# Weights as the stationary operand of a routed FFN, hidden activations left untransposed, and expert results accumulated into the output by DMA

### Which function is being tuned?

```python
# attention, on xn = layernorm(x)
k_proj = einsum('bkd,qd->bkq', ctx, W_k) + b_k
scores = einsum('bqd,bkd->bqk', xn, k_proj) + log(cell_mask) + log(seq_mask)[:, None, :]
x = x + einsum('bqd,od->bqo', softmax(scores) @ ctx, W_o) + b_o
# FFN, on xf = layernorm(x)
xn = layernorm(xf) * ln_scale + ln_bias
probs = softmax(xn @ gate_w.T)                 # 8 experts
tk_probs, tk_idx = top_k(probs, 2); tk_probs /= sum(tk_probs) + EPS
w = sum over the two of tk_probs * onehot(tk_idx)
out = swiglu(xf, sWg, sWu, sWd)                # silu(x@wg) * (x@wu) @ wd
for e in range(8):
    out = out + w[:, e:e+1] * swiglu(xf, Wg[e], Wu[e], Wd[e])
x = x + out
```

### Which lines change?

- Gate and up products: the weights are now the stationary operand, a 128 x 128 block at a time (48 matmuls of 128 columns a tile in place of 12 of 512), so h comes out with its inner dimension on partitions, as the down product needs it. The DMA transpose of h is gone, h has two buffers, and the down product runs two slots later instead of three. In 31 tiles the 48 blocks are addressed from a register.
- All 16 shared tiles come first, then the 39 expert tiles; routing steps and weight splits are spread anew over slots 0 to 22.
- x after attention is stored to the output early; each shared tile's result is added to it by a plain accumulating DMA, each expert tile's by an indirect accumulating DMA, which waits for the one before it. Rows are weighted at the eviction, by a per-slot weight that VectorE and 64 further small matmuls work out. The DRAM buffer, its reload, the additions and the last store are gone.
- In attention the cell mask's penalty is added in PSUM by one more bfloat16 matmul per half (ScalarE makes the operand) instead of two passes on GpSimd; GpSimd splits six weight chunks instead of four.

```diff
-ORDER = ([("s", s) for s in range(10)] + [("e", 0), ("s", 10), ("e", 1), ("s", 11)]
-         + [("e", i) for i in range(2, ET)] + [("s", s) for s in range(12, T)])
+ORDER = [("s", s) for s in range(T)] + [("e", i) for i in range(ET)]
...
-LAG = 3
+LAG = 2
...
+            def gate_up_by_weights(n, x, w, between):
                 q = n % 3
+                def products_of(dst, at, last):
+                    for j in range(IC):
+                        for c in range(DC):
+                            cols = slice(at + c * I + j * P, at + c * I + (j + 1) * P)
+                            for m, (part, a) in enumerate(((0, 0), (0, 1), (1, 0))):
+                                i = pe.matmul(dst[:, j * P:(j + 1) * P], w[:, part, cols], x[:, a, c, :],
+                                              start=(c == 0 and m == 0), stop=(c == DC - 1 and m == 2))
+                    i.then_inc(last, 1)
                 at_least(pe, act_ready, n - 2)
-                three(bank[2 * q][:, :], [(xh(c), xl(c), w[:, :, c * I:(c + 1) * I]) for c in range(DC)], g_done)
+                products_of(bank[2 * q], 0, g_done)
                 between()
                 at_least(pe, h_ready, n - 2)
-                three(bank[2 * q + 1][:, :],
-                      [(xh(c), xl(c), w[:, :, CH + c * I:CH + (c + 1) * I]) for c in range(DC)], u_done)
+                products_of(bank[2 * q + 1], CH, u_done)
...
-                sp.dma_start_transpose(h_t[n % 3].rearrange("p a j t -> p (a j) t"), h_parts[n % 2]).then_inc(ht_made[n % 3], 16)
...
-                act.activation(h_parts[n % 2][:, 0:I], h, ACT.Copy).then_inc(hhi_ready, 1)
+                at_least(act, d_done, n - 2)
+                act.activation(own_h(n, 0), h[n % 2], ACT.Copy).then_inc(hhi_ready, 1)
...
-            def scatter(i):
-                pool.wait_ge(y_ready, i + 1)
-                pool.indirect_dma_start(ybuf, bass.IndirectOffsetOnAxis(s_idx[:, i:i + 1], 0), y[i % 4], None
-                                        ).then_inc(y_sent[i % 4], 16)
+            def add_shared(n):
+                pool.wait_ge(y_ready, n + 1)
+                pool.dma_start(out[n * P:(n + 1) * P, :], y[n % 4], accum_op=ALU.add).then_inc(y_sent[n % 4], 16)
+            def add_expert(n):
+                i = expert_of(n)
+                pool.wait_ge(y_ready, n + 1)
+                pool.wait_ge(y_sent[(n - 1) % 4], 16 * ((n - 1) // 4 + 1))
+                pool.indirect_dma_start(out, bass.IndirectOffsetOnAxis(g_idx[:, i:i + 1], 0), y[n % 4], None, compute_op=ALU.add
+                                        ).then_inc(y_sent[n % 4], 16)
...
-                if n == LAST + 3:
-                    for k in range(4):
-                        sp.wait_ge(y_sent[k], 16 * ((ET - k + 3) // 4))
-                    sp.wait_ge(d_done, LAST + 1)
-                    for i in range(T // 2):
-                        sp.dma_start(yb2[i].rearrange("p t k d -> p t (k d)"), yb_v[i]).then_inc(y_loaded[i], 16)
...
-            def add_results(t):
-                dve.wait_ge(y_loaded[t // 2], 16)
-                dve.wait_ge(ys_added, shared_done(SLOT_OF["s", t]))
-                dve.scalar_tensor_tensor(x1[:, t, :], yb[t][:, 0, :], w1[:, t:t + 1], x1[:, t, :], ALU.mult, ALU.add
-                                         ).then_inc(first_added, 1)
-                dve.wait_ge(first_added, t + 1)
-                dve.scalar_tensor_tensor(x1[:, t, :], yb[t][:, 1, :], w2[:, t:t + 1], x1[:, t, :], ALU.mult, ALU.add
-                                         ).then_inc(out_ready, 1)
...
+                sp.dma_start(ix(out_v, c), x1_of(c)).then_inc(base_stored, 16)
...
+                    i = pe.matmul(dst, bar[:, :], barred[q][:, m, :], start=False, stop=True)
```

More of the change, by code:

```diff
@@ L29 @@
 MASKED = -1e30
-SX, SW, SG, SH = 2.0 ** 8, 2.0 ** 6, 2.0 ** 8, 4.0
+SX, SW, SG, SH, SP = 2.0 ** 8, 2.0 ** 6, 2.0 ** 8, 4.0, 2.0 ** 8
 CHUNKS = 3 * (E + 1)
[L36 to L40, removed]
-ORDER = ([("s", s) for s in range(10)] + [("e", 0), ("s", 10), ("e", 1), ("s", 11)]
-         + [("e", i) for i in range(2, ET)] + [("s", s) for s in range(12, T)])
+ATTN_CHUNKS = {b: b - 1 for b in range(1, 7)}
+POOL_CHUNKS = 6
+STAGE_OF = [k % 2 for k in range(6)] + [4 + k for k in range(6)] + [2, 3, 0, 1] + [2 + k for k in range(2)] + [k % 4 for k in range(9)]
+EXTRA_END = 12
+LATE_WEIGHTS = 21
+ORDER = [("s", s) for s in range(T)] + [("e", i) for i in range(ET)]
 FT = len(ORDER)
@@ L45 @@
 FIRST, LAST = SLOT_OF["e", 0], SLOT_OF["e", ET - 1]
-SPLITS = {8: (4,)}
-SPLITS.update({n: (2 * n - 13, 2 * n - 12) for n in range(9, 19)})
-SPLITS.update({19: (25,), 20: (26,)})
-LAG = 3
[L50 to L54, removed]
+MOVED = FIRST + E
+SPLITS = {0: (6,), 1: (7,), 2: (8,), 3: (9,), 10: (10,), 12: (11,), 13: (12,), 14: (13,), 15: (14, 15), 16: (16, 17), 17: (18, 19),
+          18: (20,), 19: (21, 22), 20: (23,), 21: (24, 25), 22: (26,)}
+LAG = 2
+ONE_OUT = FIRST
+DOWNS = {n: (n - LAG,) for n in range(LAG, FT)}
 def kind(n):
@@ L64, in expert_of @@
     return ORDER[n][1] if kind(n) == "e" else None
-def shared_done(n):
-    return sum(kind(m) == "s" for m in range(n + 1))
 def loads_of(k):
@@ L124, in xattn_moe_kernel @@
         ones_b = sb("ones_b", [P, P], BF16)
+        bar = sb("bar", [P, P], BF16)
+        one = sb("one", [P, 1])
         before = sb("before", [P, P], BF16)
@@ L135, in xattn_moe_kernel @@
         hot_lane = sb("hot_lane", [P, TOP_K * T, P], F16)
-        stage += [hot_lane[:, i * T:(i + 1) * T, :].rearrange("p k l -> p (k l)").bitcast(F32) for i in range(2)]
         x_parts = [hot_lane[:, i * 8:(i + 1) * 8, :].rearrange("p (t a c) l -> p t a (c l)", t=QT, a=2) for i in range(2)]
-        stage += extra
+        barred = [hot_lane[:, (4 + i) * 4:(5 + i) * 4, :].rearrange("p (t h) l -> p t (h l)", t=QT).bitcast(BF16) for i in range(2)]
         hot_tile = sb("hot_tile", [P, TOP_K * T, ET], F16)
@@ L143, in xattn_moe_kernel @@
         x1 = sb("x1", [P, T, D])
+        stage += [x1[:, 4 * i:4 * (i + 1), :].rearrange("p t d -> p (t d)") for i in range(2)]
+        stage += extra
+        hot_code, hot_whi, hot_wlo = [
+            x1[:, 8:16, :].rearrange("p t d -> p (t d)")[:, i * TOP_K * T * ET // 2:(i + 1) * TOP_K * T * ET // 2].bitcast(F16)
+            .rearrange("p (k i) -> p k i", i=ET) for i in range(3)]
         xf = sb("xf", [P, QT, D])
@@ L186, in xattn_moe_kernel @@
         g_act = [slot[4], sm_logs[:, :]]
-        h = slot[5]
-        h_parts = [slot[6 + i].bitcast(F16) for i in range(2)]
+        h = [slot[5], sb("h1", [P, I])[:, :]]
         h_t = [t.bitcast(F16).rearrange("p (a j t) -> p a j t", a=2, j=IC) for t in (
@@ L237, in xattn_moe_kernel @@
         y_sent = [sem(f"y_sent{i}") for i in range(4)]
-        y_loaded = [sem(f"y_loaded{i}") for i in range(T // 2)]
-        first_added, out_ready, out_stored = sem("first_added"), sem("out_ready"), sem("out_stored")
+        base_stored = sem("base_stored")
         consts_made = sem("consts_made")
@@ L266, in xattn_moe_kernel @@
             sem("cum_done"), sem("pos_ready"))
-        hot_ready, inv_done, idx_ready, w_ready = sem("hot_ready"), sem("inv_done"), sem("idx_ready"), sem("w_ready")
-        g_done, u_done, act_ready, h_ready, hhi_ready, hlo_ready, d_done, y_ready, ys_added = (
+        hot_ready, inv_done, idx_ready = sem("hot_ready"), sem("inv_done"), sem("idx_ready")
+        hot_w_ready, sum_w_done, w_ready = sem("hot_w_ready"), sem("sum_w_done"), sem("w_ready")
+        g_done, u_done, act_ready, h_ready, hhi_ready, hlo_ready, d_done, y_ready = (
             sem("g_done"), sem("u_done"), sem("act_ready"), sem("h_ready"), sem("hhi_ready"),
-            sem("hlo_ready"), sem("d_done"), sem("y_ready"), sem("ys_added"))
-        ht_made = [sem(f"ht_made{i}") for i in range(3)]
+            sem("hlo_ready"), sem("d_done"), sem("y_ready"))
         x_v = x.rearrange("(b t p) d -> b p t d", t=QT, p=P)
@@ L375, in _ @@
                     load_seq(b + 2, b % 2)
[L376 to L379, removed]
+                if 2 <= b < 6:
+                    load_chunk(b)
                 if b == 6:
-                    load_chunk(4)
-                    load_chunk(5)
-                if b == 7:
                     load_chunk(6)
                     load_chunk(7)
+                if b == 7:
+                    load_chunk(8)
+                    load_chunk(9)
             store_rows(B - 3)
             store_rows(B - 2)
-            load_chunk(8)
-            load_chunk(9)
+            load_chunk(10)
+            load_chunk(11)
             store_rows(B - 1)
-            def transpose_h(n):
-                sp.wait_ge(hlo_ready, n + 1)
-                at_least(sp, d_done, n - 2)
-                sp.dma_start_transpose(h_t[n % 3].rearrange("p a j t -> p (a j) t"), h_parts[n % 2]).then_inc(ht_made[n % 3], 16)
-            for n in range(FT):
[L399 to L414, removed]
+            sp.wait_ge(base_stored, 16 * B)
+            load_chunk(12)
```

(180 more changed lines are left out.)

103 lines of the change are left out of this document (39 added, 64 removed).

### What does the profiler show before the change?

The page is one execution under the profiler, slowest core; times in us unless marked ns, Lnnn a source line. Parts: engine busy times, 40 slices in busy tenths (PEclk is TensorE's granted clock), DMA queues, the critical chain, the costliest instruction groups (busy, mean ns, idle before and its releaser), DMA issues.

```text
span 353.8 us, 5845 instructions
## 1 busy us (share of the span) xinstructions
PE 294.7 (83%) x1757; PEld 189.2 (53%) x1757; DVE 213.6 (60%) x481; ACT 148.5 (42%) x290; POOL 139.8 (40%) x137
## 2 busy tenths in 40 slices
PE   3889689889879809597899999999899999999803
PEld 2668478775345506263456555555466556556501
DVE  2678989997548796398886533324233333333497
ACT  2457175835532702363886434324334343443200
POOL 4689469763000002520244564536345465233000
PEclk9999989998989976899999999999999999999975
DMA  7874369882787311799999879858898897944697
GB/s 230 284 260 136 74 178 262 237 270 67 199 195 112 60 30 41 215 269 191 351 205 314 176 177 162 176 136 159 159 135 203 154 179 179 165 89 107 183 380 253
DMA packets 112812, 65.03 MB, mean 184 GB/s; under 512 B 90688, under 2 KB 104784, under 8 KB 112784
## 3 DMA queue, kind: packets, MB, share of 16 engines
q1 hardware_dynamic: 109040, 54.44, 64.3%
q0 software_dynamic: 3744, 10.23, 11.5%
HBM read 33.57 MB, written 9.45 MB: 122 GB/s over the span
## 4 chain that ended last, share of the span: by engine, by line
PE 50%; DVE 21%; DMA 12%; issue 8%; ACT 5%; SPq 3%; POOL 0%; DVEq 0%; ACTq 0%
PE bank L1143 44%; PE bank L1065 6%; DMA xf<-work 3%; DMA wo<-work 3%; DVE x L1005 2%; DVE hot_lane L963 2%; DMA work<-xrows,g_idx 2%; DVE r L767 2%; DMA x<-in_x_dram 1%; DMA wk<-work 1%; DVE work L693 1%; DMA w_parts<-ybuf 1%; DVE xf L756 1%; DMA work<-work 1%; DVE work L842 1%
## 5 line engine op out<-in xcount | busy, mean ns | idle before, releaser
L1143 PE MATMUL bank<-w_parts,work 128*128 (+1 forms) x468 | 108.8, 383 | 6.1 <-DMA work<-work 4.2
L628 ACT ACTIVATE work<-work 128x512 f16<-128x512 f32 x55 | 34.6, 629 | 106.9 <-DVE work L842 40.7
L1143 PEld LDWEIGHTS bank<-w_parts,work 128*128 128x128 f16 x468 | 46.0, 98 | 55.0 <-issue 4.9
L848 DVE TENSOR_TENSOR work<-work 128x512 f16<-128x512 f32 x55 | 38.0, 690 | 61.9 <-ACT work L628 61.8
L519 POOL DMA_INDIRECT ybuf<-work,s_idx x39 | 40.8, 1046 | 86.8 <-ACT work L635 85.6
L513 POOL DMA_INDIRECT work<-xrows,g_idx x39 | 40.3, 1034 | 73.5 <-DVE s_idx L981 53.4
L1143 PE MATMUL bank<-w_parts,xt 128*128 128x512 f16 x192 | 47.6, 400 | 0.7 <-ACT work L622 0.7
L1143 PE MATMUL bank<-w_parts,wk 128*128 (+1 forms) x228 | 29.7, 283 | 13.4 <-DMA wk<-work 12.4
L842 DVE SCALAR_TENSOR_TENSOR work<-bank,work 128x512 f32<-128x512 f32 x28 | 19.3, 689 | 28.6 <-PE bank L1143 26.5
L1143 PEld LDWEIGHTS bank<-w_parts,wk 128*128 128x128 f16 x228 | 22.6, 101 | 20.8 <-DMA wk<-work 12.8
L1065 PE MATMUL bank<-work 128*128 128x256 f32 x128 | 29.8, 382 | 4.1 <-DVE x L717 1.6
(11 more groups left out here) (158 smaller groups left out, 359.1 us busy)
## 6 DMA issues: line engine op xcount, KB each, us to landing
stage<-in_experts_dram SPq DMA_DIRECT2D x11, 512.0 KB, 5.6
w_parts<-in_experts_dram SPq DMA_DIRECT2D x10, 512.0 KB, 5.2
w_parts<-ybuf SPq DMA_DIRECT2D x8, 512.0 KB, 7.0
hot_lane<-in_experts_dram SPq DMA_DIRECT2D x6, 512.0 KB, 5.3
work<-in_ctx_dk_dram SPq DMA_DIRECT2D x8, 256.0 KB, 3.3
work<-in_cell_mask_dram SPq DMA_DIRECT2D x8, 256.0 KB, 3.6
work<-in_x_dq_dram SPq DMA_DIRECT2D x8, 256.0 KB, 3.9
x<-in_x_dram SPq DMA_DIRECT2D x8, 256.0 KB, 4.6
```

What stands on the lines that cost most here:

```text
L628: act.activation(h_parts[n % 2][:, 0:I], h, ACT.Copy).then_inc(hhi_ready, 1)
L848: dve.tensor_tensor(h_parts[n % 2][:, I:2 * I], h, h_parts[n % 2][:, 0:I], ALU.subtract).then_inc(hlo_ready, 1)
L1143: i = pe.matmul(dst, a, w[:, part, :], start=(j == 0 and m == 0), stop=(j == n - 1 and m == 2))
```

### What were the times without the change?

| | |
|---|---|
| time, median of 3 (lowest to highest) | 354.32 us (352.45 to 361.94) |
| profiled execution: its own time, span | 355.53 us, 353.8 us |
| TensorE matmul, weight load busy | 294.7 us (83%), 189.2 us (53%), 1757 of each |
| VectorE, ScalarE, GpSimd busy | 213.6, 148.5, 139.8 us |
| chain that ended last | PE 50%, DVE 21%, DMA 12%, issue 8%, ACT 5% |
| mean DMA rate | 184 GB/s, 65.03 MB, 90688 of 112812 packets under 512 B |

### Did it help?

The changed kernel takes 407.98 us (median of 4, 406.22 to 408.30) against 355.45 us of the kernel before (352.45 to 361.94): 1.15 times as long, 95% interval 1.141 to 1.159. The forecast was 326 us. Some executions of a kernel run in a slower state, at a lower granted clock and some per cent longer; where a kernel has both kinds, the shorter times are the ones compared.

A forecast was written before the change was run, and what follows sets the result against it. TensorE was taken to bound the kernel from 173.83 us to the end of the expert tiles. From 354 us, 19 off for earlier waits, 20 off for the tail, 11 added for addresses and small matmuls: 326 us, range 308 to 360.

The forecast's parts named there:

- for register addresses and small matmuls: TensorE's tiles: allowance of 0.2 us a tile, +11 us, also said to cover the wait for each accumulation.
- Weight loads: TensorE: 60 loads a tile in place of 24 stay mostly hidden, 128 columns taking 53 ns at the earlier rate.
- The rival named: TensorE: load and product not overlapping, or costly register addresses; 1.3 us more in 55 tiles, near 380 us; slower 0.16.
- The first reason: TensorE, rival's first alternative: a load and its 128-column product do not overlap, some 81 ns a pair; slower 0.16.
- The second: TensorE, rival's other alternative: each register address costs the sequencer, some 81 ns a pair; slower 0.16.
- The order and the tail: Before the expert stretch, 19 of 26 us lost come back; after the last matmul, about 5 us remain, 20 back.
- The accumulations: Expert tiles: each waits for the one before to land, 4.1 us a tile against 3.9, covered by the same allowance.
- two terms: Expert tiles: 0.2 us a tile for register addresses and small matmuls, and 4.1 us a tile for serial accumulations.

### Why was the prediction wrong?

**The main cause.** The kernel became 52 us slower because, in the 31 tiles whose expert is known only at run time, TensorE has to work out the addresses of the weight blocks by 41 register instructions a tile and not 17. One comes each 124 ns. Three products of 128 columns (56 ns each, 168 ns) need two new addresses (248 ns), so the address work no longer hides: a tile takes 6.13 us in place of 3.9, 70 us in all. With fixed addresses in these tiles the 48 gate and up products fell from 4.3 to 2.7 us and the time from 408 to 374 us, where the accumulations became the limit; with results accumulated in turn into two buffers, so that this limit is gone, fixed addresses took 330 us and register addresses 402 us, a difference of 72 us. With register addresses kept but only every third product needing a new one the 48 products fell to 2.7 us as well; with the two operands swapped they stayed at 4.3 us. Put alone into the kernel before, the small products by register addresses took it from 356.8 to 418.6 us.

**The step that failed.** The forecast allowed 0.2 us a tile, 11 us in all, "for register addresses and small matmuls". It measured 2.25 us in 31 tiles, 70 us. The profile before had one matmul each 163 ns in those tiles and no gap; that showed that the address instructions of 12 wide products fit under 3.9 us, not how many would. The trace before holds what was needed: 527 register instructions in TensorE's queue, 17 a tile, two of them 124 ns apart in the median. 41 x 124 ns is 5.1 us, above 3.9. The page of the profile leaves them out of busy time, and the forecast priced them without the queue's own records.

**Weight loads.** That 60 loads a tile in place of 24 cost little was right: with fixed addresses a load and a product of 128 columns take 56 ns, 2.68 us for 48, against 54 ns for 128 columns at the rate of the products before (163 ns for 384). "TensorE: Matmul & The Clock Gate" of the Trainium skill states 56 ns for 128 columns back to back in its section "Wait — 56ns, not 53.3ns?"; this trace agrees. The same page of the Trainium skill gives about 81 ns for 128 columns in its section "Back-to-back issue gap"; the tiles with fixed addresses do not show that, and the measured 56 ns decides.

**The rival named** was that a load and its product do not overlap, or that each register address costs the sequencer: 1.3 us more in each of 55 tiles and about 380 us. (By its own terms, 354 - 19 - 20 + 55 x 1.3, it comes to some 386 us.) The first reason was false (loads and products overlap). The second was the real one, but it acts in 31 tiles, with 2.25 us each. It was held too unlikely, at less than 0.16, though no row shown bore on it.

**The order and the tail** helped, by less than forecast. The forecast took back 19 us by running the shared tiles first and dropping the transposes of h, and 20 us by a shorter tail. The changed kernel is 8 us ahead when the tiles with register addresses begin: its TensorE still waited 8.9 us for VectorE between 98 and 199 us, against 19.5 us of waits between 100 and 174 us before, and at 100 us it had done the gate and up products of three tiles and not four. Its tail after the last matmul is 16.3 us, not 5. In the tail the last results are accumulated one behind another, 4.5 us apart, and GpSimd's final drain takes 4.9 us; with results accumulated in turn into two buffers the time was 402 us, 6 us less.

**The accumulations** were taken at 4.1 us a tile from the landing time of a plain scatter, 3.5 us. They land after 3.8 us in the median, and start 4.5 to 4.8 us apart: some 0.7 us pass between a landing and the next start (in the tail, for instance, one lands at 391.82 us and the next starts at 392.57). That did not matter while a tile took 6.13 us. Without the address instructions it is the limit, at 374 us, which is still above the kernel before; only with fixed addresses and two accumulated buffers, which leaves out adding the two, did the kernel reach 330 us. That this is near the 326 forecast is in part luck: in that run the tail gained 14 us where 20 were forecast, and all that lies ahead of it 12 us where 19 less 11 were. So two terms had to hold for the gain, and neither did. Why the accumulations are serial at all is in "DMA: Bandwidth & Descriptors" of the Trainium skill, "Rules for kernel authors": an accumulating DMA reads its destination and writes it later, and another write in between is lost, so the earlier DMA's semaphore is waited for. No run here tried it on one buffer without the wait.

### What carries over to other kernels?

Splitting a matmul into smaller ones multiplies the address work of its operands as well as its loads. Where an operand's address comes from a register, count the register instructions in the queue's own records and multiply by their distance (124 ns here): they were hidden where the products per new address took longer (three of 56 ns, 168 ns), and set the pace where these took less (84 ns). Products that share an address should stand side by side, as a load at an unchanged address waits for no register instruction (15 ns behind the load before it). And when one of two chains is shortened, price the other by its full start-to-start distance, not by its landing time.

### What did the runs show of the hardware?

- A register instruction ahead of a matmul is recorded with 46 ns, but one address costs 124 ns from load to load; a load at an unchanged address follows after 15 ns. The 124 ns are the same for a stationary and a streamed operand.
- An accumulating indirect DMA of 128 rows of 1 KB keeps GpSimd 1.58 us, a plain scatter of the same rows 1.03 us; they land after 3.8 and 3.5 us.
- The changed kernel, whose last act is a DMA from GpSimd, ended with a drain of 4.9 us on that engine, 401.01 to 405.94 us; the run with two buffers and fixed addresses had one of the same length. In the kernel before, GpSimd's drain took 7.7 us from 326.1 us on, hidden behind VectorE's additions.
